# Output gate of a four-layer triangle kernel: stacked high and low halves, products of 128x64 and 64x64 instead of 128x128

## The chip, the cores and the metric

One core of one Trainium2 chip runs the whole program. The metric is the device time of one execution in microseconds. Engines are named as in the profile: PE (TensorE, the matrix products), PEld (the loading of PE's weights), DVE (VectorE), ACT (ScalarE), POOL (GpSimd), SP (SyncE, which issues most DMAs).

## The reference

x has 1 x 256 x 256 tokens of 64 channels. Four layers follow one another, each of this form (the names of layer 3):

```python
x = x + _L3_conv_ref(_gn(x), ...)
# in a layer
xn = _layernorm(x, ln_in_g, ln_in_b)
left = jax.nn.sigmoid(xn @ Wlg + blg) * (xn @ Wl + bl)
right = jax.nn.sigmoid(xn @ Wrg + brg) * (xn @ Wr + br)
out = jnp.einsum('bkic,bkjc->bijc', left, right)
out = jax.nn.sigmoid(xn @ Wog + bog) * (_layernorm(out, ln_out_g, ln_out_b) @ Wo + bo)
```

Layers 0 and 1 multiply by the output gate before the product with the output weights, layers 2 and 3 behind it. The change concerns `sigmoid(xn @ Wog + bog)`, the output gate.

## The kernel before

Tokens are handled in pairs: the 128 partitions hold the 64 channels of two tokens, one of each side of the image. A chunk is 2048 pairs, a tile 512 pairs; a layer has 16 chunks or 64 tiles. A layer runs in stages: `norm` centers and scales x, splits it into a high and a low half in fp16 and stores both to DRAM (XH or XHA); `project` and `contract` run twice, for half of the hidden channels each, with the weights' high and low halves in `halves_of_w`; `finish` normalizes the product, applies the output gate and the output weights and adds x. Every engine's instructions are written out in order by hand, and semaphores tie the engines together.

XH and XHA hold four blocks of 64 channels: block 0 is the high half of side 0, block 1 its low half, block 2 the low half of side 1, block 3 its high half. In `finish`, `load_xh` (L996) brings both halves of a chunk: one buffer with the high halves of both sides (blocks 0 and 3), one with the low halves (blocks 1 and 2); channel c of side s lies in partition 2c + s.

`fold(number)` prepares a layer's weights: DVE scales them, PE projects them (`project_pe`, L336), DVE splits them into `whigh` and `wlow` of 128 x 320, and makes from the gate's 64 columns the two matrices `wog` of 128x128, in which row 2c + s holds the weights of channel c in the 64 columns of side s and zeros in the others. The rows of channels run 0 to 63 and again 0 to 63 in `whigh` except for the gate's columns, which are brought into the order 2c + s by `by_row` and `by_channel`. The fold of layer 0 runs in the entry stage, those of layers 1 to 3 within the first contraction of the layer before.

On PE a finish repeats for each tile t: `turn` (four transposes, L1554, which need a normalized chunk and a free bank), `out_gate` (three products with `wog`, L1566: high weights with high x, high weights with low x, low weights with high x, all in fp16 into one bank), and the output projection of an earlier tile in fp32: `project_out` (L1573, one product of 128x128, which the profile shows as two passes) in layers 0 to 2, and in layer 3 `project_pair` (L1584, for every second tile four products of 64x64) and `turn_back` (four transposes, L1594). ACT scales or copies the transposes (L1612, L1616) and applies the sigmoid (L1621); DVE multiplies and adds (L1705, L1712, L1720) and normalizes the next chunk (L1453 to L1458); POOL shares in that (L1665, L1674). Other products that the prediction speaks of: L690 in `norm`, four products of 64x64 with 512 columns; L697 in `norm`, 128x128; L349 in `fold`, one column.

Of the kernel before, what the change touches and what calls it, by code (L numbers as in the profile page):

```python
# [44 lines left out]
F16 = mybir.dt.float16  # L45
ALU = mybir.AluOpType
# [27 lines left out]
K_CENTER, K_MEAN, K_GROUP, K_IDENT, K_DROP, K_LAST, K_SIDE, K_CENTER_OUT, K_END = \  # L74
    0, 128, 256, 384, 512, 640, 768, 770, 898
# [28 lines left out]
def build(nc, x_in, masks, consts, params, out):  # L104
    ctx = ExitStack()
    with ctx:
# [54 lines left out]
        wogs = [[sb(f"wog{i}{part}", [P, P], F16) for part in range(2)] for i in range(2)]  # L161
# [148 lines left out]
        def fold(number):  # L310
# [4 lines left out]
            prm, vec, wog, unscale = prms[number % 2], vector_of(number), wogs[number % 2], unscales[number % 2]  # L315
# [4 lines left out]
            wfold, blast, wout_w, blast_gate, drop_gate, last_gate = \  # L320
                (rings[0][0][:, a:a + n] for a, n in ((0, 320), (320, P), (448, P), (576, P), (704, P), (832, P)))
            wfold, blast, blast_gate, drop_gate, last_gate = \
                (v[0:C, :] for v in (wfold, blast, blast_gate, drop_gate, last_gate))

            def by_channel(v):
                return v.rearrange("p (w c) -> p c w", w=2)

            def by_row(v):
                return v.rearrange("p (c w) -> p c w", w=2)
# [4 lines left out]
            def project_pe(pe):  # L334
                pe.wait_ge(folded.s, folded.n + (6 if late else 5))
                for cols, drop, blast_, last_ in ((slice(0, 256), K(K_DROP, C), blast, K(K_LAST, 1)),  # L336
                                                  (slice(256, 320), drop_gate, blast_gate, last_gate[0:1, :])):
                    pe.matmul(projected_w[:, cols], drop, wfold[:, cols], start=True, stop=False)
                    pe.matmul(projected_w[:, cols], blast_, w_cat[:, cols], start=False, stop=False)
                    last = pe.matmul(projected_w[:, cols], last_, prm[0:1, W_BIAS:W_BIAS + 320][:, cols],  # L340
                                     start=False, stop=True)
                last.then_inc(weights.s, 1)
                if late:
                    pe.matmul(centered_w, K(K_CENTER_OUT), wout_w, start=True, stop=True)
                    pe.matmul(biased_w, w_out, vec(V_OB), start=True, stop=True).then_inc(late_folded.s, 1)
# [13 lines left out]
            def start(dve):  # L359
                dve.tensor_scalar(wfold, w_cat, vec(V_NW, C), None, ALU.mult).then_inc(folded.s, 1)  # L360
                dve.tensor_scalar(blast, K(K_LAST, C), vec(V_NB, C), None, ALU.mult).then_inc(folded.s, 1)
                dve.tensor_scalar(by_row(blast_gate), by_channel(K(K_LAST, C)), vec(V_NB, C), None, ALU.mult) \
                    .then_inc(folded.s, 1)
                dve.tensor_copy(by_row(drop_gate), by_channel(K(K_DROP, C))).then_inc(folded.s, 1)
                dve.tensor_copy(by_row(last_gate), by_channel(K(K_LAST, C))).then_inc(folded.s, 1)
# [19 lines left out]
            def rest(dve):  # L385
# [13 lines left out]
                dve.wait_ge(weights.s, weights.n + 14)  # L399
                for part, w in enumerate((whigh, wlow)):  # L400
                    dve.tensor_tensor(wog[part][:, :].rearrange("p (s h) -> p h s", s=2),
                                      w[:, 256:320].unsqueeze(2).broadcast_to([P, C, 2]),
                                      kst[:, K_SIDE:K_SIDE + 2].unsqueeze(1).broadcast_to([P, C, 2]),
                                      ALU.mult).then_inc(weights.s, 1)
# [3 lines left out]
        def advance_fold(number):  # L408
            advance((weights, 16), (folded, 5))
# [586 lines left out]
        def load_xh(sp, layer, homes, c):  # L996
            ut, vb = at(c)
            for part in range(2):
                buf = homes.xh[c % len(homes.xh)][part]
# [840 lines left out]
```

## Time and profile before

| | us |
|---|---|
| three runs, median (lowest to highest) | 2086.19 (2081.47 to 2086.61) |
| the profiled execution | 2083.57 |
| its span on the core | 2081.8 |
| PE busy in the span | 1857.6 |
| DVE busy | 1693.1 |
| ACT busy | 1585.0 |
| POOL busy | 602.0 |

Busy times are means over stages with different limits, so they do not say what one stage waits for. Ends of matrix products are modelled and overlap the next start; the distance from start to start is what a product takes in a stream.

### The profile page before, as it was taken

The page shows a single profiled execution, that of the slowest core. Times are in us where ns is not written, and L with a number is a line of the kernel's source. Part 1 is how long each engine was busy: PE and PEld are TensorE (multiplying, and loading weights), DVE is VectorE, ACT ScalarE, POOL GpSimd, SP SyncE. Part 2 cuts the span into 40 slices and gives each one's busy share as a digit, 9 for nine tenths or more (in the row PEclk, how much of TensorE's full clock was granted, in tenths as well). Part 3 has the DMA queues.
Part 4 walks back from the last instruction along what each step waited for, and adds up shares of the span by engine and source line. Part 5 has one row for each costly group of instructions (what it writes and reads, how often), then busy time and mean ns, then how long its engine had stood idle before and what let it go on. Part 6 is the DMA issues. An engine that isn't in the chain of part 4 may idle for free. (4 is left out here: it accounts for less than half of the span.)

```text
span 2081.8 us, 44989 instructions
## 1 busy us (share of the span) xinstructions
PE 1857.6 (89%) x14620; PEld 1249.0 (60%) x14620; DVE 1693.1 (81%) x2717; ACT 1585.0 (76%) x2204; POOL 602.0 (29%) x579
## 2 busy tenths in 40 slices
PE   5798979789888999989989899999997989999998
PEld 4324959555422777855632498987552248878554
DVE  6799989989689868778969896988775987777775
ACT  4698969769899657658989884876888976676676
POOL 1001919265200000016500290741871000000655
PEclk8899989999999999999999999999999999999999
DMA  9599938289789838269979984926997994864897
GB/s 395 226 314 298 250 82 242 81 306 358 306 268 332 301 122 295 69 242 384 418 251 313 280 220 127 282 77 252 392 419 250 311 321 165 273 204 152 298 366 316
DMA packets 297398, 549.55 MB, mean 264 GB/s; under 512 B 14768, under 2 KB 170416, under 8 KB 273712
## 3 DMA queue, kind: packets, MB, share of 16 engines
q1 hardware_dynamic: 295680, 538.38, 74.7%
q10 hardware_dynamic: 1584, 9.51, 1.1%
q8 instruction: 69, 1.13, 0.2%
q14 instruction: 65, 0.53, 0.1%
HBM read 371.67 MB, written 176.16 MB: 263 GB/s over the span
## 5 line engine op out<-in xcount | busy, mean ns | idle before, releaser
L1665 POOL TENSOR_TENSOR LR<-LR,sum 128x2048 f32<-128x2048 f32 x30 | 136.6, 4552 | 512.1 <-DVE LR L1458 512.1
L1674 POOL TENSOR_TENSOR LR<-LR 128x512 f32<-128x512 f32 x96 | 136.5, 1444 | 484.7 <-DVE LR L1720 468.9
L697 PE MATMUL bank<-LR,kst 128*128 128x512 f32 x512 | 252.5, 616 | 8.9 <-ACT LR L719 6.6
L897 POOL TENSOR_TENSOR msgs<-sigs,mask_sb 128x256 f32<-128x256 f32 x192 | 129.3, 689 | 393.0 <-ACT sigs L871 389.5
L1554 PEld LDWEIGHTS bank<-kst,LR 128*128 128x128 f32 x1024 | 152.0, 193 | 110.5 <-issue 89.3
L1566 PE MATMUL bank<-LR,wog 128*128 128x512 f16 x768 | 213.8, 388 | 4.8 <-ACT msgs L1621 4.0
L697 PEld LDWEIGHTS bank<-LR,kst 128*128 128x128 f32 x512 | 86.9, 189 | 178.9 <-issue 172.7
L1039 PE MATMUL bank<-LR 128*128 128x256 f32 x768 | 169.6, 383 | 7.0 <-DVE LR L936 4.2
L1554 PE MATMUL bank<-kst,LR 128*128 128x128 f32 x1024 | 161.5, 282 | 15.6 <-ACT sigs L1616 8.6
L1297 PE MATMUL bank<-LR 128*128 128x256 f32 x768 | 166.6, 379 | 7.0 <-DVE LR L936 4.2
L1039 PEld LDWEIGHTS bank<-LR 128*128 128x128 f32 x768 | 146.4, 192 | 27.4 <-DVE LR L936 4.6
L1297 PEld LDWEIGHTS bank<-LR 128*128 128x128 f32 x768 | 145.7, 190 | 27.2 <-DVE LR L936 4.6
L719 ACT ACTIVATE LR<-bank,epsx 128x1024 f32<-128x1024 f32 x128 | 142.7, 1115 | 24.9 <-PE bank L697 21.5
L713 ACT ACTIVATE LR<-bank,small 128x1024 f32<-128x1024 f32 x128 | 140.6, 1099 | 17.3 <-PE bank L690 17.2
L833 PE MATMUL bank<-whigh,kept 128*128 128x128 f16 x1024 | 134.6, 230 | 8.8 <-DVE LR L925 8.5
L723 ACT ACTIVATE LR<-LR 128x1024 f32<-128x1024 f32 x128 | 135.3, 1057 | 4.1
L833 PEld LDWEIGHTS bank<-whigh,kept 128*128 128x128 f16 x1024 | 130.6, 150 | 10.0 <-DVE LR L925 9.7
L690 PE MATMUL bank<-LR,cen 64*64 64x512 f32 x752 | 108.0, 650 | 30.2 <-DVE squares L739 13.9
L833 PE MATMUL bank<-wlow,kept 128*128 128x128 f16 x1024 | 134.1, 230 | 0.0
L871 ACT ACTIVATE sigs<-bank,small 128x256 f32<-128x256 f32 x256 | 120.1, 477 | 16.8 <-PE bank L833 10.9
L833 PEld LDWEIGHTS bank<-wlow,kept 128*128 128x128 f16 x1024 | 130.9, 150 | 0.0
L1612 ACT ACTIVATE bank<-bank,prm 128x512 f32<-128x512 f32 x128 | 96.8, 756 | 42.0 <-PE bank L1554 40.4
(234 smaller groups left out, 4785.0 us busy)
## 6 DMA issues: line engine op xcount, KB each, us to landing
LR<-XT SPq DMA_DIRECT2D x89, 1024.0 KB, 9.0
XT<-LR SPq DMA_DIRECT2D x47, 1024.0 KB, 8.4
kept<-XH SPq DMA_DIRECT2D x64, 512.0 KB, 6.0
LR<-XH SPq DMA_DIRECT2D x64, 512.0 KB, 6.5
kept<-XHA SPq DMA_DIRECT2D x64, 512.0 KB, 5.0
LR<-XHA SPq DMA_DIRECT2D x64, 512.0 KB, 6.6
OS<-kept SPq DMA_DIRECT2D x12, 2048.0 KB, 8.3
LR<-OS SPq DMA_DIRECT2D x48, 512.0 KB, 10.3
```

Of the source, the lines that this page charges most:

```text
L697: last = pe.matmul(banks[3][:, u * BANK:(u + 1) * BANK], K(K_MEAN), sq[t % 3][:, u * BANK:(u + 1) * BANK], start=True, stop=True)
L713: act.activation(sq[t % 3], banks[(t + 1) % 3][:, :], ACT.Square, bias=cb).then_inc(squared.s, 1)
L719: act.activation(lnv[t % 2], banks[3][:, :], ACT.Ln, bias=epsx[:, :], scale=1.0 / X_SCALE ** 2).then_inc(logged.s, 1)
L723: act.activation(rs[t % 3], lnv[t % 2], ACT.Exp, scale=-0.5).then_inc(rooted.s, 1)
L833: last = pe.matmul(bank(g)[:, j * P:(j + 1) * P], tokens(h, g // 4, g % 4, j, slice(0, P)), w[:, half * P:(half + 1) * P], start=part == 0 ...
L897: pool.tensor_tensor(msg[g], sig[g], mask_sb[:, kt, bass.ds(m, 4)].unsqueeze(1).broadcast_to([P, C, 4]), ALU.mult).then_inc(gates_masked.s, 1)
L1039: last = pe.matmul(banks[e % 3][:, c * N:(c + 1) * N], src[:, kt, off_a + ch, ut * P:(ut + 1) * P], src[:, kt, off_b + ch, :], start=kt == ...
L1297: last = pe.matmul(banks[e % 3][:, c * N:(c + 1) * N], src[:, kt, off_a + 4 * g + c, ut * P:(ut + 1) * P], src[:, kt, off_b + 4 * g + c, : ...
L1554: last = pe.transpose(by_token(turn_bank(t))[:, :, j, :], n_t[c % len(nrm)][:, :, 4 * q + j], K(K_IDENT))
L1566: last = pe.matmul(bank(2 + t % 2), wog[w][:, :], pair_cols(x, q) if k_is_b else by_b(x, q), start=(w, part) == (0, 0), stop=w == 1)
L1665: pool.tensor_tensor(v, v, token(sum2, c, C), ALU.mult).then_inc(normalized.s, 1)
L1674: pool.tensor_tensor(by_b(x_of(c), q) if end else by_token_cols(x_of(c), q), by_token(gated[t % 4]), by_token_cols(xi[c % len(xi)], q), AL ...
```

## The change

The two buffers that `load_xh` fills now hold one side each: the high half in 64 partitions and the low half in the other 64 (side 0: high, low; side 1: low, high). The gate is made from `whigh` and `wlow` directly. For each side, one product takes the 64 gate columns of `whigh` over all 128 rows, which sums high weights with high x and with low x; one product takes 64 rows of `wlow` with the 64 high rows of x. The sides write the lower and the upper 64 partitions of the same bank. `wog`, its two DVE products, the column K_SIDE of the constants and the rearranged gate columns of the fold are gone; `project_pe` has three products of 320 columns instead of three of 256 and three of 64.

```diff
             def project_pe(pe):
-                pe.wait_ge(folded.s, folded.n + (6 if late else 5))
-                for cols, drop, blast_, last_ in ((slice(0, 256), K(K_DROP, C), blast, K(K_LAST, 1)),
-                                                  (slice(256, 320), drop_gate, blast_gate, last_gate[0:1, :])):
-                    pe.matmul(projected_w[:, cols], drop, wfold[:, cols], start=True, stop=False)
-                    pe.matmul(projected_w[:, cols], blast_, w_cat[:, cols], start=False, stop=False)
-                    last = pe.matmul(projected_w[:, cols], last_, prm[0:1, W_BIAS:W_BIAS + 320][:, cols],
-                                     start=False, stop=True)
-                last.then_inc(weights.s, 1)
+                pe.wait_ge(folded.s, folded.n + (3 if late else 2))
+                pe.matmul(projected_w, K(K_DROP, C), wfold, start=True, stop=False)
+                pe.matmul(projected_w, blast, w_cat, start=False, stop=False)
+                pe.matmul(projected_w, K(K_LAST, 1), prm[0:1, W_BIAS:W_BIAS + 320],
+                          start=False, stop=True).then_inc(weights.s, 1)
...
-                dve.tensor_scalar(by_row(blast_gate), by_channel(K(K_LAST, C)), vec(V_NB, C), None, ALU.mult) \
-                    .then_inc(folded.s, 1)
-                dve.tensor_copy(by_row(drop_gate), by_channel(K(K_DROP, C))).then_inc(folded.s, 1)
-                dve.tensor_copy(by_row(last_gate), by_channel(K(K_LAST, C))).then_inc(folded.s, 1)
...
-                dve.wait_ge(weights.s, weights.n + 14)
-                for part, w in enumerate((whigh, wlow)):
-                    dve.tensor_tensor(wog[part][:, :].rearrange("p (s h) -> p h s", s=2),
-                                      w[:, 256:320].unsqueeze(2).broadcast_to([P, C, 2]),
-                                      kst[:, K_SIDE:K_SIDE + 2].unsqueeze(1).broadcast_to([P, C, 2]),
-                                      ALU.mult).then_inc(weights.s, 1)
...
         def load_xh(sp, layer, homes, c):
             ut, vb = at(c)
-            for part in range(2):
-                buf = homes.xh[c % len(homes.xh)][part]
-                blocks = slice(0, 4, 3) if part == 0 else slice(1, 3)
+            for side, buf in enumerate(homes.xh[c % len(homes.xh)]):
                 if layer["k_is_b"]:
-                    sp.dma_start(buf, XH[ut, blocks, :, vb, :, :].rearrange("s c g f -> c s (g f)")) \
-                        .then_inc(loaded_xh[c % 4].s, 16)
+                    rows = XH[ut, 2 * side:2 * side + 2, :, vb, :, :].rearrange("w c g f -> (w c) (g f)")
                 else:
-                    sp.dma_start(buf, XHA[blocks, :, ut, 16 * vb:16 * vb + 16, :].rearrange("s c j a -> c s (j a)")) \
-                        .then_inc(loaded_xh[c % 4].s, 16)
+                    rows = XHA[2 * side:2 * side + 2, :, ut, 16 * vb:16 * vb + 16, :].rearrange("w c j a -> (w c) (j a)")
+                sp.dma_start(buf, rows).then_inc(loaded_xh[c % 4].s, 16)
...
+            gate_high, gate_low = (w[:, 256:320] for w in halves_of_w[number % 2])
...
-                    for w, part in ((0, 0), (0, 1), (1, 0)):
-                        x = xh[c % len(xh)][part]
-                        last = pe.matmul(bank(2 + t % 2), wog[w][:, :], pair_cols(x, q) if k_is_b else by_b(x, q),
-                                         start=(w, part) == (0, 0), stop=w == 1)
+                    xs = [pair_cols(x, q) if k_is_b else by_b(x, q) for x in xh[c % len(xh)]]
+                    sides = [slice(C * side, C * side + C) for side in range(2)]
+                    for rows, x in zip(sides, xs):
+                        pe.matmul(bank(2 + t % 2)[rows, :], gate_high, x, start=True, stop=False)
+                    for rows, x in zip(sides, xs):
+                        last = pe.matmul(bank(2 + t % 2)[rows, :], gate_low[rows, :], x[rows], start=False, stop=True)
                     last.then_inc(gate_projected.s, 1)
```

The order of the instructions on SP, ACT and POOL is the same but for the shapes of the loads. On PE, in the finish of layer 0, the rows of two tiles stood like this before (the sizes are those of the output; LR is the arena that holds the chunks of x):

```order
L1554 MATMUL bank<-kst,LR 128x8x16 x4
L1566 MATMUL bank<-LR,wog 128x512 x3
L1573 MATMUL bank<-squares,prm 128x512
L1554 MATMUL bank<-kst,LR 128x8x16 x4
L1566 MATMUL bank<-LR,wog 128x512 x3
L1573 MATMUL bank<-squares,prm 128x512
```

The same place on PE in the changed kernel:

```order
L1530 MATMUL bank<-kst,LR 128x8x16 x4
L1543 MATMUL bank<-LR,whigh 64x512 x2
L1545 MATMUL bank<-LR,wlow 64x512 x2
L1551 MATMUL bank<-squares,prm 128x512
L1530 MATMUL bank<-kst,LR 128x8x16 x4
L1543 MATMUL bank<-LR,whigh 64x512 x2
L1545 MATMUL bank<-LR,wlow 64x512 x2
L1551 MATMUL bank<-squares,prm 128x512
```

Three products of one shape between the transposes and the projection have become two pairs of two other shapes; nothing else moved.

On PE in the finish of layer 3, where the projection is of 64x64 already, two tiles before:

```order
L1554 MATMUL bank<-kst,LR 128x8x16 x4
L1566 MATMUL bank<-LR,wog 128x512 x3
L1594 MATMUL bank<-kst,LR 128x128 x4
L1554 MATMUL bank<-kst,LR 128x8x16 x4
L1566 MATMUL bank<-LR,wog 128x512 x3
L1584 MATMUL bank<-sigs,wout_c 64x512 x4
L1594 MATMUL bank<-kst,LR 128x128 x4
```

The same two tiles in the changed kernel:

```order
L1530 MATMUL bank<-kst,LR 128x8x16 x4
L1543 MATMUL bank<-LR,whigh 64x512 x2
L1545 MATMUL bank<-LR,wlow 64x512 x2
L1572 MATMUL bank<-kst,LR 128x128 x4
L1530 MATMUL bank<-kst,LR 128x8x16 x4
L1543 MATMUL bank<-LR,whigh 64x512 x2
L1545 MATMUL bank<-LR,wlow 64x512 x2
L1562 MATMUL bank<-sigs,wout_c 64x512 x4
L1572 MATMUL bank<-kst,LR 128x128 x4
```

In every second tile the low pair now stands directly ahead of the projection, in the other tiles ahead of the transposes back.

On PE in the fold within the first contraction of layer 1, before (L1039 is the contraction):

```order
L1039 MATMUL bank<-LR 128x256 x32
L338 MATMUL bank<-sigs,kst 128x256
L339 MATMUL bank<-prm,sigs 128x256
L340 MATMUL bank<-prm,kst 128x256
L338 MATMUL bank<-sigs 128x64
L339 MATMUL bank<-prm,sigs 128x64
L340 MATMUL bank<-prm,sigs 128x64
L344 MATMUL bank<-sigs,kst 128x128
```

The same place in the changed kernel:

```order
L1014 MATMUL bank<-LR 128x256 x32
L327 MATMUL bank<-sigs,kst 128x320
L328 MATMUL bank<-prm,sigs 128x320
L329 MATMUL bank<-prm,kst 128x320
L332 MATMUL bank<-sigs,kst 128x128
```

The second group of three is gone and the first is wider.

## Rows read from the trace of the kernel before

**Rows 1.** The four finishes, a stretch each; columns in the first row.

```profile
core 0: us, PE busy (x) PEld busy (x) DVE busy (x) ACT busy (x) POOL busy (x), PEclk, DMA share, GB/s
419.00:557.00 138.00, 130.08 (x576) 77.82 (x576) 119.29 (x224) 118.25 (x166) 74.76 (x22) 0.97 0.86 326
...
910.00:1056.00 146.00, 130.92 (x576) 77.19 (x576) 126.93 (x235) 121.90 (x170) 74.78 (x22) 0.96 0.89 352
...
1435.00:1572.00 137.00, 131.19 (x583) 76.89 (x582) 102.88 (x172) 113.35 (x168) 99.81 (x71) 0.99 0.96 377
...
1919.00:2082.00 163.00, 144.39 (x965) 85.59 (x964) 112.19 (x137) 111.48 (x200) 92.08 (x71) 0.95 0.84 321
```

**Rows 2.** Timeline of PE, first finish: start us, duration us, line, operation, count.

```profile
473.98 0.61 PE L1554 MATMUL bank<-kst,LR 128*128 128x128 f32 x4
474.42 0.81 PE L1566 MATMUL bank<-LR,wog 128*128 128x512 f16 x3
475.07 1.02 PE L1573 MATMUL bank<-squares,prm 128*128 128x512 f32 x2
475.93 0.61 PE L1554 MATMUL bank<-kst,LR 128*128 128x128 f32 x4
```

**Rows 3.** Timeline of PE, third finish.

```profile
1516.60 0.81 PE L1566 MATMUL bank<-LR,wog 128*128 128x512 f16 x3
1517.38 1.10 PE L1573 MATMUL bank<-sigs,wout_c 128*128 128x512 f32 x2
```

**Rows 4.** Timelines of PE in the first norm: a stretch of 0.03 us, then more.

```profile
121.50 0.66 PE L690 MATMUL bank<-LR,cen 64*64 64x512 f32 x4 [0.45 <-DVE squares L739]
...
122.52 1.98 PE L697 MATMUL bank<-LR,kst 128*128 128x512 f32 x4
```

**Rows 5.** Timeline of PE, last finish.

```profile
1952.46 0.60 PE L1594 MATMUL bank<-kst,LR 128*128 128x128 f32 x4
...
1953.35 0.81 PE L1566 MATMUL bank<-LR,wog 128*128 128x512 f16 x3
1954.09 1.09 PE L1584 MATMUL bank<-sigs,wout_c 64*64 64x512 f32 x8
1955.11 0.66 PE L1594 MATMUL bank<-kst,LR 128*128 128x128 f32 x4
```

**Rows 6.** Timeline of PE in the entry around L349.

```profile
29.93 0.66 PE L489 MATMUL bank<-kst,LR 128*128 128x128 f32 x4 [3.82 <-POOL LR L466]
30.42 0.27 PE L349 MATMUL bank<-kst,small 128*1 128x128 f32 x1
30.53 0.60 PE L489 MATMUL bank<-kst,LR 128*128 128x128 f32 x4
```

**Rows 7.** Timeline of PE, the fold in layer 2's first contraction.

```profile
1264.24 0.70 PE L338 MATMUL bank<-sigs,kst 64*128 64x256 f32 x2
1264.77 0.59 PE L339 MATMUL bank<-prm,sigs 64*128 64x256 f32 x2
1265.30 0.69 PE L340 MATMUL bank<-prm,kst 1*128 1x256 f32 x2
...
1266.87 0.49 PE L344 MATMUL bank<-sigs,kst 128*128 128x128 f32 x2
```

**Rows 8.** Weight loads by line: count, ns min/median/max, first and last start.

```profile
L349 PEld LDWEIGHTS bank<-kst,small x4: 79/79/84, 30.3 to 1279.0; 128*1 128x1 f32 x4
...
L1566 PEld LDWEIGHTS bank<-LR,wog x768: 95/98/152, 420.6 to 2067.8; 128*128 128x128 f16 x192
...
L1584 PEld LDWEIGHTS bank<-sigs,wout_c x128: 129/132/223, 1928.9 to 2068.4; 64*64 64x64 f32 x128
```

**Rows 9.** Stretches of first contractions; columns as in rows 1.

```profile
743.00:800.00 57.00, 53.40 (x273) 45.29 (x271) 42.24 (x80) 31.04 (x32) 0.00 (x0) 1.00 0.56 185
...
262.00:310.00 48.00, 33.84 (x214) 22.00 (x213) 40.72 (x68) 29.37 (x32) 2.14 (x4) 0.87 0.34 88
```

**Rows 10.** DVE's longer product for the gate's weights, by line.

```profile
L401 DVE TENSOR_TENSOR wog<-wlow,kst x4: 950/956/961, 49.5 to 1297.5; 128x128 f16<-128x128 f16 x4
```

**Rows 11.** DMA issues: count, KB each, us from issue to landing.

```profile
LR<-XH SPq DMA_DIRECT2D x64, 512.0 KB, 6.5
```

More of the change, by code:

```diff
@@ L71 @@
 ]
-K_CENTER, K_MEAN, K_GROUP, K_IDENT, K_DROP, K_LAST, K_SIDE, K_CENTER_OUT, K_END = \
-    0, 128, 256, 384, 512, 640, 768, 770, 898
+K_CENTER, K_MEAN, K_GROUP, K_IDENT, K_DROP, K_LAST, K_CENTER_OUT, K_END = \
+    0, 128, 256, 384, 512, 640, 768, 896
 W_CAT, W_BIAS, W_OUT, W_VEC, W_END = 0, 320, 640, 768, 773
@@ L160, in build @@
         halves_of_w = [[sb(f"w{name}{i}", [P, 320], F16) for name in ("high", "low")] for i in range(2)]
-        wogs = [[sb(f"wog{i}{part}", [P, P], F16) for part in range(2)] for i in range(2)]
         cen = sb("cen", [P, P])
@@ L310, in fold @@
         def fold(number):
-            prm, vec, wog, unscale = prms[number % 2], vector_of(number), wogs[number % 2], unscales[number % 2]
+            prm, vec, unscale = prms[number % 2], vector_of(number), unscales[number % 2]
             whigh, wlow = halves_of_w[number % 2]
@@ L319, in fold @@
             most, scale = small[:, 8:9], small[:, 10:11]
[L320 to L329, printed above, removed]
+            wfold, blast, wout_w = (rings[0][0][:, a:a + n] for a, n in ((0, 320), (320, P), (448, P)))
+            wfold, blast = (v[0:C, :] for v in (wfold, blast))
             wproj, magnitudes = rings[1][0][:, 0:320], rings[1][0][:, 320:640]
@@ L398, in rest @@
                 dve.tensor_tensor(wlow[:, :], wproj, whigh[:, :], ALU.subtract).then_inc(weights.s, 1)
-                dve.wait_ge(weights.s, weights.n + 14)
-                for part, w in enumerate((whigh, wlow)):
-                    dve.tensor_tensor(wog[part][:, :].rearrange("p (s h) -> p h s", s=2),
-                                      w[:, 256:320].unsqueeze(2).broadcast_to([P, C, 2]),
-                                      kst[:, K_SIDE:K_SIDE + 2].unsqueeze(1).broadcast_to([P, C, 2]),
-                                      ALU.mult).then_inc(weights.s, 1)
             return project_pe, turn_pe, spread_pe, on_act, start, copy, greatest, row, rest
         def advance_fold(number):
-            advance((weights, 16), (folded, 5))
+            advance((weights, 14), (folded, 2))
             if not LAYERS[number]["gate_first"]:
@@ L1470, in finish @@
             consumed = mean_off if gate_first else normalized
-            vec, wog, unscale, bias_c = vector_of(number), wogs[number % 2], unscales[number % 2], bias_cs[number % 2]
+            vec, unscale, bias_c = vector_of(number), unscales[number % 2], bias_cs[number % 2]
+            gate_high, gate_low = (w[:, 256:320] for w in halves_of_w[number % 2])
             w_out = prms[number % 2][:, W_OUT:W_OUT + P] if gate_first else wout_cs[number % 2][:, :]
@@ L1774, in constants @@
     k[:, K_LAST:K_LAST + P] = 1 / C
-    k[:, K_SIDE:K_SIDE + 2] = np.arange(P)[:, None] % 2 == np.arange(2)[None, :]
     return k
```

## Prediction

> **What bounds the kernel now.** I read the four finishes first, because the change sits there: the table of stretches [rows 1] gives PE 130.1 of 138 us in the first, 130.9 of 146 in the second, 131.2 of 137 in the third and 144.4 of 163 in the last, at a granted clock of 0.95 to 1.00. DVE and ACT are busy 103 to 127 us in the first three. A busy share alone does not say who sets the pace, so I went to the timeline of PE in the first finish [rows 2]. The reader is to take differences of the starts there, since ends are modelled. One tile goes: four transposes at 473.98, three gate products at 474.42, the out projection (two passes, since it is fp32) at 475.07, the next tile's transposes at 475.93. That is 0.44 + 0.65 + 0.86 = 1.95 us, with each item starting exactly when the one before has streamed: a gate product takes 0.65 / 3 = 0.216 us, a pass of the out projection 0.43. 64 such tiles make 125 of the some 131 us in which PE works through a finish. So PE sets the pace in the finishes, and what the change does to PE's tile is what it does to the time. DVE at 119.3 / 64 = 1.86 us a tile and ACT at 118.3 / 64 = 1.85 us stand close behind [rows 1].
>
> In the third finish PE is late once in four tiles: from the gate at 1516.60 to the projection at 1517.38 are 0.78 us, not 0.65 [rows 3]; about 0.2 us of PE's time is lost there in each chunk.
>
> **What is removed and added in a finish.** Removed: 3 gate products of 128x128, 0.65 us a tile. Added: 2 products of 128x64 (the high pair) and 2 of 64x64 (the low pair). The questions are whether the two of a pair run side by side, and what it costs to change the shape in which the array is used.
>
> *Side by side.* The nearest row is L690, which sends four 64x64 products to the four quadrants. In a stretch of 0.03 us all four have started, and together they last 0.66 us, of which one alone is 0.64 [rows 4]. Two of these four read the same 64 rows and write the two halves of one bank, as the high pair does with 128 rows. I take each pair as one slot of 0.22 us. The bound from the other side is one after another: 0.43 us for a pair.
>
> *Changing the shape.* In the last finish, a gate product set starts at 1953.35 and so has streamed at 1954.00; the 64x64 projection behind it starts at 1954.09 [rows 5]: 0.09 us lost on going from 128 to 64 rows. Going back, L1584 takes from 1954.09 to 1955.11, 1.02 us: two passes are 0.86, its own weights 0.05 (below), leaving 0.1 for the way back [rows 5]. The fold shows the same for 64 rows to 1: L339 starts at 1264.77, two passes of 256 columns (0.215 each) end at 1265.20, and L340 starts at 1265.30 [rows 7]. What is lost further is the load of the first weights, which otherwise lies under the product before. After the way back, L697's four products take 1.98 us [rows 4]; from [rows 2] (1.02 for two, one pass 0.43) they would take 1.88, so 0.10 us for 128 fp32 columns. For 64 columns in fp32 I read 132 ns against the 79 of a one-column load: 0.05 us; for 128 columns in fp16 98 against 79 or 84: 0.015 us [rows 6, 8]. The low pair loads 64 fp16 columns, of which there is no row: 0.015 and 0.05 are the bounds, and I take 0.03.
>
> *Changing the columns alone.* From the transposes (128x128) to the high pair (128x64) only the columns change. The nearest row is L349, 128 rows by one column, among transposes: the four transposes of 29.93 last 0.66, so the last of them started at 0.27 before 30.59, at 30.32; L349 starts at 30.42 and the next transpose at 30.53 [rows 6], the ordinary step of 0.11 us on both sides. So I put this change at nothing; the other bound is that it costs as much as a change of rows, 0.09 + 0.03. The Trainium skill (TensorEngine Tiling (Array Packing), Key Properties) says that every change of the tiling mode drains the engine; by that the high pair would pay too and a tile would come to 2.18 us rather than 2.06. The rows agree with it for changes of rows and not for this one.
>
> *The tile after:* transposes 0.44, high pair 0.22, to 64 rows 0.09, low pair 0.22 + 0.03, back to 128 rows 0.09, projection 0.86 + 0.10: 2.05 to 2.06 us. Against 1.95 that is **0.11 us more**: the slot saved (0.43 for two pairs instead of 0.65) is worth less than the two changes of rows with the loads that they expose (0.31). 64 tiles make 7.0 us a finish. PE's waits in the first two finishes, which come from DVE and ACT that fall behind, shrink a little: 1 us each. In the third, half of the 0.2 us per chunk goes: 16 x 0.1 = 1.6. So +6.0, +6.0 and +5.4 us.
>
> *The last finish* differs: its projection is 64x64 already and stands behind every second gate. There the low pair is in the projection's shape. Odd tile before: 0.65 + 0.09 + 0.05 = 0.79; after: 0.22 + 0.09 + 0.25 = 0.56, 0.23 less; the way back to the transposes is paid as now. Even tile: before 0.65; after 0.22 + 0.09 + 0.25 + 0.09 + 0.06 (first transposes' weights: 0.66 rather than 0.60 for four) = 0.71, 0.06 more. Per two tiles 0.17 less, 32 times 5.4 us; other engines end some waits there, so I take **-4.5** (bounds 0 and -5.4).
>
> **The fold** loses three products and five DVE instructions in each of four places. On PE it now takes from 1264.24 to 1266.87, 2.63 us [rows 7]. After: six passes of 320 columns (0.215 x 320 / 256 = 0.27 each) 1.61, two exposed loads 0.20, two changes of rows 0.18: 1.99 us, 0.6 less. In the second and third layer's first contraction PE sets the pace (53.4 of 57 us busy [rows 9]): -0.6 each. In the first layer's contraction DVE is busier (40.7 of 48 us [rows 9]); there the two products that made the gate's weights, the longer 0.95 us [rows 10], and three small ones go, some 2 us of DVE: between 0 and -2, I take -1. In the entry the fold lies under the load of x: 0. Sum -2.2. In the two PE-bound contractions the DVE instructions have cover (42.2 of 57 us busy); without cover they would give 2 us more each.
>
> **The loads** of XH keep their count, bytes (2 x 512 KB a chunk) and rows of 4 KB; only which partition gets which row changes. They land in 6.5 us [rows 11], under the 7.8 us of a chunk's four tiles, and are issued at least one chunk ahead: 0. They would matter only if a landing came near 8 us.
>
> **Sum.** +6.0 + 6.0 + 5.4 - 4.5 - 2.2 = +10.7 us. The profiled execution took 2083.57 us (its span 2081.8 and 1.8 around it), which gives 2094.3; the median of the three runs is 2086.19, 2.6 above it, and gives 2096.9. I say **2096**. Its own bounds: +2 (the low pair's load at 0.015, waits that shrink twice as much, the last finish at -5.4, the fold at -4) to +25 (load at 0.05, nothing absorbed, the last finish at 0): 2086 to 2110.
>
> **Rivals.**
> 1. *The change of columns drains as well* (the bound above): 0.12 us more in each of 256 tiles, some 29 us after absorption: 2125. Against it stand L349's steps of 0.11; for it, that L349 has one column at the array's edge and needs no second half. 0.15.
> 2. *The low pair runs one after the other*, since its two products lie in different rows and write one bank. In L690 and L1584 different rows always go to different banks, so no row excludes it. 0.21 us more in 256 tiles: 2083.6 + 10.7 + 53 = 2147. The Trainium skill (TensorEngine Tiling (Array Packing), Gotcha 1: PSUM Pressure) says that different row tiles cannot use one bank at the same time; but these two write different partitions of it. 0.12.
> 3. *Faster: the way back costs nothing*, because the projection's weights are loaded beside the low pair, whose two products leave half of the array free. Then 0.19 of the 0.31 goes, a tile takes 1.87 and DVE and ACT at 1.86 hold it near 1.90: -0.05 x 192 = -10, the last finish -9, the fold -2: 2062 to 2065. The point from which it decides: the two changes together must cost under 0.2 us, not 0.31. L1584 to L1594 and L690 to L697 both pay. 0.07.
> 4. *No change that can be told*: DVE and ACT's stalls, 1.86 of 1.95 us away, swallow most of the 0.11: +2 to +4, 2086 to 2090. 0.08.
>
> The forecast itself has 0.58. What a measurement of this kernel tells from no change is about 0.3%, 6.3 us. Of the forecast's 0.58 I put 0.45 above that line and 0.13 within. Slower: 0.45 + 0.15 + 0.12 = 0.72; same: 0.13 + 0.08 = 0.21; faster: 0.07. The range 2084 to 2130 holds the forecast, rivals 1 and 4: 0.81.
>
> **What would show it.** In the first three finishes tiles of PE 2.05 to 2.07 us apart; the two products of each pair starting within 0.01 us; 0.09 us between the high pair's end and the low pair, and again before the projection, whose two passes take 0.96; in the last finish two tiles in 4.07 instead of 4.24; the fold at 2.0 us on PE. I am wrong if a tile comes out at 1.95 or below (the changes of rows overlap), at 2.18 (columns drain) or at 2.27 (a pair in sequence).

## The result, and the profile after

The changed kernel takes 2106.24 us (median of four runs, 2103.32 to 2108.96) where the kernel before took 2085.31 beside it: a ratio of 1.0095, 95% interval 1.0078 to 1.0112. A second set on another occasion gave 1.0070 (1.0050 to 1.0089). So it is slower by 0.5 to 1.1%, 10 to 23 us. The forecast, 2096, lies 0.5% above before: right in sign and at the low end in size. That it lies so near is luck: as the runs show, it is the sum of errors of opposite sign.

The four finishes of the changed kernel in the table of stretches, cut at each finish's first transpose and last product (columns as in [rows 1], whose stretches are 2 to 7 us longer than the finishes):

```profile
core 0: us, PE busy (x) PEld busy (x) DVE busy (x) ACT busy (x) POOL busy (x), PEclk, DMA share, GB/s
417.70:560.30 142.60, 141.32 (x640) 71.56 (x640) 118.09 (x221) 117.60 (x164) 74.34 (x22) 0.99 0.85 308
919.90:1071.30 151.40, 143.61 (x640) 71.97 (x640) 125.21 (x233) 119.79 (x167) 74.25 (x22) 0.97 0.85 335
1450.80:1596.00 145.20, 142.33 (x641) 72.08 (x639) 101.34 (x167) 113.88 (x165) 97.24 (x69) 0.98 0.89 350
1945.00:2101.80 156.80, 144.61 (x1025) 82.54 (x1023) 111.28 (x136) 113.44 (x199) 92.32 (x71) 0.95 0.85 323
```

PE is now busy 141.3 of 142.6 us in the first. Cut in the same way the four took 136.0, 143.4, 134.0 and 156.5 us before: +6.6, +8.0, +11.2 and +0.3. The second profile has 142.6, 151.5, 145.2 and 156.8, so these stand. The stretches ahead of the four finishes scatter more: 419.9, 355.4, 381.5 and 349.6 us before, 417.7, 359.7, 379.6 and 349.0 in the first profile after, 417.1, 356.9, 376.3 and 349.0 in the second.

The timeline of PE in the first finish, where [rows 2] had 473.98, 474.42, 475.07, 475.93:

```profile
473.94 0.61 PE L1530 MATMUL bank<-kst,LR 128*128 128x128 f32 x4
474.48 0.41 PE L1543 MATMUL bank<-LR,whigh 128*64 128x512 f16 x2
474.82 0.40 PE L1545 MATMUL bank<-LR,wlow 64*64 64x512 f16 x2
475.15 1.12 PE L1551 MATMUL bank<-squares,prm 128*128 128x512 f32 x2
476.11 0.61 PE L1530 MATMUL bank<-kst,LR 128*128 128x128 f32 x4
```

Take differences of starts again. From tile to tile it is 2.17 us, where 1.95 stood before and 2.05 to 2.06 was forecast. The transposes take 0.54 instead of 0.44: this is the loss on the change of columns that the prediction put at nothing. The high pair lasts 0.34 to the low pair's start, the low pair 0.33 to the projection, the projection 0.96 as forecast. The two products of a pair start 3 to 4 ns apart in all 256 tiles of the profile.

In the last finish, where [rows 5] stood:

```profile
1995.04 0.41 PE L1543 MATMUL bank<-LR,whigh 128*64 128x512 f16 x2
1995.38 0.40 PE L1545 MATMUL bank<-LR,wlow 64*64 64x512 f16 x2
1995.71 0.66 PE L1572 MATMUL bank<-kst,LR 128*128 128x128 f32 x4
1996.20 0.61 PE L1530 MATMUL bank<-kst,LR 128*128 128x128 f32 x4
1996.75 0.41 PE L1543 MATMUL bank<-LR,whigh 128*64 128x512 f16 x2
1997.09 0.40 PE L1545 MATMUL bank<-LR,wlow 64*64 64x512 f16 x2
1997.10 1.25 PE L1562 MATMUL bank<-squares,wout_c 64*64 64x512 f32 x8
1998.28 0.65 PE L1572 MATMUL bank<-kst,LR 128*128 128x128 f32 x4
1998.77 0.61 PE L1530 MATMUL bank<-kst,LR 128*128 128x128 f32 x4
1999.31 0.41 PE L1543 MATMUL bank<-LR,whigh 128*64 128x512 f16 x2
```

Two tiles now take 1999.31 - 1995.04 = 4.27 us (before 4.24, forecast 4.07). The projection in 64x64 starts 0.01 us behind the low pair, so there is no loss between equal shapes, as forecast; but each tile pays 0.09 us between its transposes and the high pair.

The fold on PE, answering to [rows 7]:

```profile
1276.91 0.80 PE L327 MATMUL bank<-sigs,kst 64*128 64x320 f32 x2
1277.56 0.70 PE L328 MATMUL bank<-prm,sigs 64*128 64x320 f32 x2
1278.18 0.80 PE L329 MATMUL bank<-prm,kst 1*128 1x320 f32 x2
1278.91 0.49 PE L332 MATMUL bank<-sigs,kst 128*128 128x128 f32 x2
```

From 1276.91 to 1278.91 are 2.00 us: forecast 1.99.

### The profile page after: what moved, and what is told of

Read it like the earlier page. It is cut to its first block and busy times, and to the rows that moved or that the text cites. A ratio compares the mean times of both kernels' runs of the same rounds, so it can differ in the third digit from the quotient of the medians.

```text
span 2107.2 us, 45433 instructions
## 1 busy us (share of the span) xinstructions
PE 1896.4 (90%) x14852; PEld 1231.0 (58%) x14852; DVE 1686.8 (80%) x2697; ACT 1588.1 (75%) x2204; POOL 600.4 (28%) x579
## 5 line engine op out<-in xcount | busy, mean ns | idle before, releaser
L1643 POOL TENSOR_TENSOR LR<-LR,sum 128x2048 f32<-128x2048 f32 x30 | 136.5, 4550 | 530.0 <-DVE LR L1433 530.0
L697 ACT ACTIVATE LR<-bank,epsx 128x1024 f32<-128x1024 f32 x128 | 142.6, 1114 | 25.3 <-PE bank L675 21.9
L811 PE MATMUL bank<-whigh,kept 128*128 128x128 f16 x1024 | 133.4, 229 | 7.9 <-DVE LR L903 7.7
L849 ACT ACTIVATE sigs<-bank,small 128x256 f32<-128x256 f32 x256 | 119.5, 475 | 17.4 <-PE bank L811 11.9
L849 ACT ACTIVATE squares<-bank,small 128x256 f32<-128x256 f32 x256 | 119.9, 478 | 9.0 <-PE bank L811 3.8
```

Of the source, the lines that this page charges most:

```text
L697: act.activation(lnv[t % 2], banks[3][:, :], ACT.Ln, bias=epsx[:, :], scale=1.0 / X_SCALE ** 2).then_inc(logged.s, 1)
L811: last = pe.matmul(bank(g)[:, j * P:(j + 1) * P], tokens(h, g // 4, g % 4, j, slice(0, P)), w[:, half * P:(half + 1) * P], start=part == 0 ...
L849: act.activation(sig[g], bank(g).rearrange("p (m c) -> p c m", m=4)[:, C:, :], ACT.Sigmoid, scale=unscale).then_inc(gates_ready.s, 1)
L1643: pool.tensor_tensor(v, v, token(sum2, c, C), ALU.mult).then_inc(normalized.s, 1)
```

## Experiments

Line numbers differ from kernel to kernel; the operands and shapes in a row tell which product it is. Finish times are cut as above, from each kernel's profiled execution; sets run at different times stand beside their own runs of before, so ratios are compared.

**1. Is it PE's tile alone?** The kernel before, with one more product of 128x128 in each tile of layers 0 to 2.

```diff
                     for w, part in ((0, 0), (0, 1), (1, 0)):
                         x = xh[c % len(xh)][part]
+                        if not end and (w, part) == (0, 0):
+                            pe.matmul(bank(2 + t % 2), wog[w][:, :], pair_cols(x, q) if k_is_b else by_b(x, q),
+                                      start=True, stop=True)
```

> The kernel before with a fourth gate product of 128x128 in every tile of the first three finishes (the first product is made twice, the second time over the first). Nothing else of the change is in it. Theory: the changed kernel is longer in the first three finishes only because a tile is 0.22 us longer on PE (2.17 instead of 1.95), and the other engines' stalls swallow part of 64 x 0.22 = 14 us in each. A fourth product adds 0.216 us, so tiles stand 2.17 us apart and the three finishes grow by the same 6 to 11 us each, some 25 in all: 2110 us. Rival: part of the loss comes from elsewhere, the new loads or the order in which the sides become ready; then this kernel stays clearly under 2106. Second rival: nothing is swallowed here, 192 x 0.216 = 41: 2126.

Measured: 2111.8 us, ratio 1.0106 (1.0088 to 1.0124); finishes 142.8, 151.4, 143.8, 155.5 us. A tile on the timeline:

```profile
474.76 0.61 PE L1554 MATMUL bank<-kst,LR 128*128 128x128 f32 x4
475.20 0.38 PE L1567 MATMUL bank<-LR,wog 128*128 128x512 f16 x1
475.42 0.81 PE L1569 MATMUL bank<-LR,wog 128*128 128x512 f16 x3
476.07 1.02 PE L1576 MATMUL bank<-sigs,prm 128*128 128x512 f32 x2
476.93 0.61 PE L1554 MATMUL bank<-kst,LR 128*128 128x128 f32 x4
```

Tiles 2.17 us apart, with no pair, no new load and no new fold, give the first two finishes of the changed kernel within 0.2 us and the third within 1.4. (The third is 145.2 us in both profiles of the changed kernel, but 143.8, as here, in experiment 3, whose finishes have the same instructions.) The finishes' loss is PE's tile; loads, ACT and the order of the sides have no part that can be told.

**2. The last finish alone.** Layers 0 to 2 as before, the change only in layer 3 (its fold, loads and `out_gate`, chosen by `number == 3`).

> The change in the fold, the loads and the finish of layer 3 alone. Theory: the way from the transposes to the high pair drains (0.09 us) here as well, once a tile, which eats the 0.17 us that were forecast for two tiles; two tiles come to 4.27 instead of 4.24 us, and the fold of one layer gives back 0.6: 2085 to 2087 us, no difference from before that can be told. Rival, the term of the prediction: 4.07 us for two tiles, -4.5: 2081.

Measured: 2086.8 us, ratio 1.0000 (0.9985 to 1.0014); the last finish 156.7 us (before 156.5). The -4.5 of the prediction would have been 0.9978, outside the interval.

**3. The fold.** The changed kernel with the removed work put back: the separate group of products for 64 columns, and, with results that nothing uses, three small DVE instructions and two DVE products like those that made `wog`.

> The changed kernel, with the fold's removed work put back without use: three products of 64 columns beside three of 256, three small DVE instructions, and the two DVE products of 128x128. Theory: the fold is worth 2.2 us, 0.6 in the second and third layer's contraction and 1 in the first: 2108 us. Rival: other work hides all of it: 2106. Second rival: it is worth the full 2 us of DVE wherever it stands: 2112.

Measured: 2112.01 us, ratio 1.0114 (1.0093 to 1.0136), against 1.0095 and 1.0070 of the changed kernel: +0.2 to +0.4%, 4 to 9 us; its interval overlaps that of the first set (up to 1.0112) and lies just above that of the second (up to 1.0089). In the profiles the stretch up to the first finish is 420.6 us with the work put back, 417.7 and 417.1 without and 419.9 before: some 3 us, where 1 was forecast. The other profiles bear this out: 419.9 to 422.9 us in the four kernels with the old fold there, 416.7 to 419.2 in nine of the ten profiles with the new one (422.4 in the tenth, `mixed`). The later contractions are not told apart (378.5 with it in layer 2, 379.6 and 376.3 without). All sets together give an estimate: take what a kernel's time changed against before (by its ratio), less what its four finishes changed in its profile. What is left lies outside the finishes: -1.4, +1.1 and -1.1 us in `before_plus`, `last_only` and `old_fold`, which have the old fold in three or four layers, and -2.3 to -11.4, in the mean -5.9, in the eight sets with the new one. So the sign holds, and the fold is worth some 5 us, about twice the forecast; how that divides among the layers is open.

**4. One change of shape less.** The changed kernel with `wlow`'s gate columns padded with zeros to 128 rows for each side, so that all four products are 128x64.

```diff
+                for side, pad in enumerate(pads[number % 2]):
+                    own, other = (slice(C * k, C * k + C) for k in (side, 1 - side))
+                    dve.tensor_copy(pad[own, :], wlow[own, 256:320]).then_inc(weights.s, 1)
+                    dve.tensor_scalar(pad[other, :], wlow[other, 256:320], 0.0, None, ALU.mult).then_inc(weights.s, 1)
...
-                    for rows, x in zip(sides, xs):
-                        last = pe.matmul(bank(2 + t % 2)[rows, :], gate_low[rows, :], x[rows], start=False, stop=True)
+                    for rows, x, pad in zip(sides, xs, pads[number % 2]):
+                        last = pe.matmul(bank(2 + t % 2)[rows, :], pad[:, :], x, start=False, stop=True)
```

> The changed kernel, with the low weights of each side padded with zeros to 128 rows, so that the low pair is 128x64 like the high pair; the fold gets four small DVE instructions for it. Theory: every change of shape, of columns alone too, costs 0.09 us and leaves the next weights' load uncovered. One of the three changes of a tile goes: from the high pair to the low 0.216 us instead of 0.333, from the low pair to the projection 0.33 as before, a tile 2.06 instead of 2.18. In the last finish the projection pays the change instead: two tiles 4.18. With some 0.6 of the gross gain left, 2090 us (2086 to 2094). Rival: only a change of rows drains on the way back, so the step from the low pair to the projection falls to 0.22 too and a tile to 1.95: 2078 us. Second rival: the cost sits in the pairs and not in the changes; 2.18 and 2106.

Measured: 2087.74 us, ratio 0.9994 (0.9984 to 1.0005); finishes 138.2, 146.8, 136.5, 153.9. The timeline:

```profile
472.72 0.61 PE L1536 MATMUL bank<-kst,LR 128*128 128x128 f32 x4
473.26 0.41 PE L1549 MATMUL bank<-LR,whigh 128*64 128x512 f16 x2
473.50 0.38 PE L1551 MATMUL bank<-LR,pad 128*64 128x512 f16 x2
473.81 1.13 PE L1557 MATMUL bank<-squares,prm 128*128 128x512 f32 x2
474.77 0.49 PE L1536 MATMUL bank<-kst,LR 128*128 128x128 f32 x3
```

2.05 us a tile: from the high to the low pair 0.24, that is 0.02 beyond the product although the shape stays; from the low pair to the projection 0.31, of which 0.216 is the product. So a change of columns alone costs 0.09 us on the way back too, and the rival that it is free there falls. This kernel is also the test of the prediction's absorption: it has the tile that was forecast for the change, and its first three finishes grow by 2.2, 3.4 and 2.5 us, not by 6.0, 6.0 and 5.4.

**5. Why [rows 6] misled: transposition or number of columns?** The changed kernel with one more instruction between a tile's second and third transpose, a different one in each of three tiles, and none in the fourth.

```diff
                     for j in range(4):
+                        if j == 2 and t % 4 == 0:
+                            pe.transpose(by_token(turn_bank(t))[0:1, :, 3, :], small[:, 8:9], K(K_IDENT))
+                        if j == 2 and t % 4 == 1:
+                            pe.matmul(by_token(turn_bank(t))[0:1, :, 3, :], small[:, 8:9], K(K_IDENT), start=True, stop=True)
+                        if j == 2 and t % 4 == 2:
+                            pe.transpose(by_token(turn_bank(t))[0:C, :, 3, :], K(K_MEAN)[:, 0:C], K(K_IDENT))
                         last = pe.transpose(by_token(turn_bank(t))[:, :, j, :],
```

> The changed kernel, with one more instruction between the second and the third transpose of a tile, its result written over by the fourth transpose: in one tile of four a transposition of one column (the form that showed no loss in the entry before the change), in the next a one-column fp32 product (two passes), in the third a transposition of 64 columns, in the fourth none. To be read is the step from the transpose before to it and from it to the one behind: 0.11 without a drain, 0.20 with one. Theory A, a change to 32 columns or fewer does not drain: the one-column forms 0.11 on both sides, the 64 columns 0.20. Theory B, transpositions do not drain whatever their columns: 0.11 in the first and third form, 0.20 around the product. Theory C, only a step beside a wait hid it in the entry: 0.20 in all three.

Measured (one execution, 2145.89 us). The timeline of three tiles around the added instruction, which is the one on L1531, L1533 or L1535:

```profile
436.11 0.38 PE L1536 MATMUL bank<-kst,LR 128*128 128x128 f32 x2
436.33 0.27 PE L1531 MATMUL bank<-kst,small 128*1 128x128 f32 x1
436.44 0.39 PE L1536 MATMUL bank<-kst,LR 128*128 128x128 f32 x2
...
438.39 0.38 PE L1536 MATMUL bank<-kst,LR 128*128 128x128 f32 x2
438.71 0.38 PE L1533 MATMUL bank<-kst,small 128*1 128x128 f32 x2
439.02 0.49 PE L1536 MATMUL bank<-kst,LR 128*128 128x128 f32 x2
...
441.07 0.38 PE L1536 MATMUL bank<-kst,LR 128*128 128x128 f32 x2
441.29 0.27 PE L1535 MATMUL bank<-kst 128*64 128x128 f32 x1
441.40 0.39 PE L1536 MATMUL bank<-kst,LR 128*128 128x128 f32 x2
```

Two transposes take 0.22 us. The transposition of one column starts 0.22 behind the first of them and is left after 0.11: no loss. The transposition of 64 columns the same. The one-column product starts after 0.32, and its two passes and the way out take 0.31, where two steps of 0.11 would make 0.22: 0.10 lost on each side. So theory B: fp32 transpositions pay nothing, whatever their columns; a product pays, even with one column. L349 in [rows 6] is a transposition. The Trainium skill (TensorEngine Tiling (Array Packing), Tile-to-Partition Mapping, Restrictions) says that tiling the columns disables the transposing mode for fp32 input; by that a narrow fp32 transposition is no change of mode at all, and these steps agree. That this is the mechanism, the runs do not show by themselves.

**6. Narrower tiles.** The high pair as four products of 128x32.

```diff
-                    for rows, x in zip(sides, xs):
-                        pe.matmul(bank(2 + t % 2)[rows, :], gate_high, x, start=True, stop=False)
+                    for k in range(4):
+                        pe.matmul(bank(2 + t % 2)[32 * k:32 * k + 32, :], gate_high[:, 32 * (k % 2):32 * (k % 2) + 32],
+                                  xs[k // 2], start=True, stop=False)
```

> The changed kernel, with the high pair made as four products of 128x32 in place of two of 128x64. Theory 1, every change of columns drains, to 32 as to 64: the step from the last transpose to the first of them stays 0.206 us, the four start within 0.02 us, the step to the low pair stays 0.33, time as the changed kernel, 2106. Theory 2, 32 columns do not drain, as the one-column instruction in the entry did not: 0.113, a tile 2.08, some 2095. Theory 3, the four do not run side by side: a tile 2.39 or more, above 2120.

Measured (one execution): 2104.6 us; from the transposes' last to the first product 0.207 us in the median of 64 tiles, the four 3 ns apart, 0.32 to the low pair. A tile on the timeline:

```profile
473.17 0.61 PE L1530 MATMUL bank<-kst,LR 128*128 128x128 f32 x4
473.71 0.40 PE L1543 MATMUL bank<-LR,whigh 128*32 128x512 f16 x4
474.04 0.40 PE L1546 MATMUL bank<-LR,wlow 64*64 64x512 f16 x2
```

Theory 1: 32 columns pay as 64 do.

**7. Fewer changes by making two gates together.** At every odd t the products of tiles t - 1 and t stand behind t's transposes: high, high, low, low (`two_tiles`), and with the padded low weights in layers 0 to 2 (`two_tiles_padded`).

```diff
+                    if t % 2 == 0:
+                        return
...
+                    for k, xs in enumerate(both):
+                        for rows, x in zip(sides, xs):
+                            pe.matmul(bank(2 + k)[rows, :], gate_high, x, start=True, stop=False)
+                    for k, xs in enumerate(both):
+                        for side, (rows, x) in enumerate(zip(sides, xs)):
+                            last = pe.matmul(bank(2 + k)[rows, :], gate_low[rows, :], x[rows], start=False, stop=True)
+                        last.then_inc(gate_projected.s, 1)
```

> The changed kernel, with the gates of two tiles made together behind the transposes of the second: high pair, high pair, low pair, low pair. Theory: each change of shape costs 0.09 us and leaves a load uncovered, whatever stands behind it in the new shape; so the three changes of a tile are paid once for two tiles. Two tiles: transposes 8 x 0.11, the projection of the even one 0.86 without a loss, then 0.206 + 0.216 + 0.333 + 0.216 + 0.330 + 0.533 + 0.429 in the odd one: 3.91 us or 1.96 a tile, as before the change, so the first three finishes take what they took before. In the last finish two tiles take 3.88 instead of 4.24 us, 8 to 11 less. With 2 from the fold: 0.994 of before, 2076 us. Rival: the gate of the even tile now comes a tile later and ACT applies two sigmoids in a row, so the next four products wait for ACT, some tenths every two tiles; then 2088 us or more.

> As the kernel with two gates together, and in layers 0 to 2 the low weights are padded with zeros to 128 rows, so that all eight products of two tiles there are 128x64 (the last layer keeps 64x64 for the low pairs, beside its projection). Theory: two changes instead of three for two tiles: 0.678 + 0.975 + 0.206 + 0.216 + 0.236 + 0.216 + 0.309 + 0.533 + 0.429 = 3.81 us, 1.905 a tile, 2.9 us less than before in 64 tiles, of which half may be seen; 0.992 of before, 2071 us. Rival: DVE and ACT, at 1.85 us a tile, set the pace at such a tile; no less than the kernel without the padding, 0.994.

Measured: 2133.75 us, 1.0218 (1.0191 to 1.0246), and 2126.56 us, 1.0186 (1.0161 to 1.0210), where 0.994 and 0.992 were expected; finishes 150.9, 159.7, 148.4, 161.5 and 147.1, 155.8, 147.3, 161.0. The rival of the first decided, the wait for ACT; the padding still takes 1 to 4 us off each of the first three finishes. PE of the first of them, in its first finish:

```profile
501.26 0.61 PE L1530 MATMUL bank<-kst,LR 128*128 128x128 f32 x4
502.47 0.62 PE L1548 MATMUL bank<-LR,whigh 128*64 128x512 f16 x4 [0.61 <-ACT squares L1605]
503.03 0.62 PE L1551 MATMUL bank<-LR,wlow 64*64 64x512 f16 x4
...
506.38 0.62 PE L1548 MATMUL bank<-LR,whigh 128*64 128x512 f16 x4
506.94 0.62 PE L1551 MATMUL bank<-LR,wlow 64*64 64x512 f16 x4
```

and ACT in the same place:

```profile
503.47 0.69 ACT L1605 ACTIVATE msgs<-bank,small 128x512 f32<-128x512 f32 x1 [0.50 <-PE bank L1551]
504.06 0.74 ACT L1596 ACTIVATE bank<-bank,prm 128x512 f32<-128x512 f32 x1
504.72 0.69 ACT L1605 ACTIVATE msgs<-bank,small 128x512 f32<-128x512 f32 x1
505.29 0.76 ACT L1596 ACTIVATE bank<-bank,prm 128x512 f32<-128x512 f32 x1
507.38 0.69 ACT L1605 ACTIVATE squares<-bank,small 128x512 f32<-128x512 f32 x1 [1.34 <-PE bank L1551]
```

Where nothing waits, two tiles take 506.38 - 502.47 = 3.91 us, as worked out. But PE waits 0.61 us at 502.47 for a sigmoid (L1605) that frees a gate bank, and ACT waits 0.50 and 1.34 us for the gates (L1551): the two engines wait for each other in turn. In the first finish PE's rows show 10.0 us of waits for ACT ahead of the gates, where the kernel before had 1.5 in its first finish.

**8. The two gates a tile earlier.** On top of `two_tiles_padded`. Order in odd steps: transposes, projection, gates of t and t + 1; in the last finish low pairs ahead of the high pairs, beside the projection (`next_pair`); this order in the last finish alone, on top of experiment 4 (`next_pair_last`).

> As the kernel with two gates together and padding, but the gates of two tiles (this one and the next) are made behind the projection of every odd tile, a tile ahead of where they stood, so that the sigmoids that free their two banks lie a projection and a set of transposes back; in the last finish the order is projection (64x64), low pairs (64x64), high pairs. Theory: it was the wait for ACT that cost the 39 to 45 us of the two kernels that gated two tiles behind the transposes of the second, and not PE's own steps, which came out as worked out. Without the wait two tiles take 3.75 us in the first three finishes (1.88 a tile) and 3.86 in the last (before 4.24): with half of the 4.5 us of each finish absorbed -7, the last -8 to -11, the fold -2: 0.991 of before, 2071 us. Rival: ACT has two sigmoids to make in a row wherever the gates stand, waits once for the gates and PE once for ACT: 2110 or more.

> The kernel with padded low weights (2.06 us a tile in the first three finishes, 8 us above before), and in the last finish alone the order projection, two low pairs, two high pairs for every two tiles. Theory: the last finish goes from 153.9 to some 146 us: 2080, 0.996 of before. Rival: in the last finish POOL and ACT set the pace once PE is shorter: 2087, no change from the padded kernel.

Measured: 2099.06 us, 1.0056 (1.0035 to 1.0076), finishes 134.1, 146.2, 133.4 and 175.5; and 2109.83 us, 1.0106 (1.0089 to 1.0122), last finish 175.5 again. Half of the theory held: the first three finishes are 10 to 14 us shorter than in `two_tiles_padded`. Its gain against before did not come: two tiles take 3.82 us in the median of the first two finishes and 3.80 in the third instead of 3.75, and these finishes change by -1.9, +2.8 and -0.6 us, where -7 in sum was expected. In the last finish, 19 us longer than before instead of 8 to 11 shorter, PE waits for ACT as the rival of `next_pair` has it, and `next_pair_last` misses both its theory (2080) and its rival (2087). The waits (groups of PE there: busy time and mean of one, then the idle time before them and what ended it):

```profile
L1536 PE MATMUL bank<-kst,LR 128*128 128x128 f32 x256 | 43.6, 296 | 12.3 <-ACT sigs L1609 8.5 <-ACT squares L1609 3.8
...
L1555 PE MATMUL bank<-LR,wlow 64*64 64x512 f16 x128 | 20.6, 394 | 15.2 <-ACT msgs L1614 9.0 <-ACT squares L1614 6.2
```

15.2 us of waits for ACT stand ahead of the low pairs and 12.3 ahead of the transposes: the sigmoids (L1614) and the scaling of the transposes (L1609) are late there. ACT is not short of time, with 110 us busy in 175; it stands idle itself ahead of its copy of what PE turns back:

```profile
L1621 ACT ACTIVATE LR<-bank 128x512 f32<-128x512 f32 x63 | 37.9, 603 | 61.2 <-PE bank L1587 61.2
```

Before, these waits were 40.6 us. So in this order the two engines hold each other up; which of the waits begins it was not shown.

**9. The parts that were good, together.** Layers 0 to 2 as in `next_pair`, the last finish as in experiment 4; and the changed kernel once more beside it.

> Layers 0 to 2 as in the kernel that makes the gates of two tiles behind every odd tile's projection (its first three finishes took 134.1, 146.2 and 133.4 us), the last finish as in the kernel with padded low weights (153.9 us, where two gates together took 175.5 and the kernel before 156.5). Theory: the stages add up, so that kernel's 2099 less 21.6: 2077 to 2078 us, 0.996 of before. Rival: the stages before a finish vary by as much from run to run, and nothing is left that can be told from before: 2083 to 2087.

> The changed kernel once more, beside the last one on one chip. Theory: between the finish of layer 0 and that of layer 1 its first profile shows 359.7 us and that of before 355.4, though nothing of the change lies there but one fold; if that is the spread of single executions, a second profile lies elsewhere between 355 and 361, and the ratio to before stays at 1.008 to 1.011. Rival: the new fold costs there, 359 to 360 again.

Measured: `mixed` 2080.66 us, 0.9966 (0.9954 to 0.9979), finishes 134.0, 146.2, 132.7, 153.5: the stages add up, and this version is faster than both kernels, by 0.3% against before. Of that the last finish gives 3.0 us and the first three together 0.5; the rest, some 3.5, lies outside the finishes, where the fold is. The changed kernel gave 2102.48 us, 1.0070 (1.0050 to 1.0089), a little under the expected 1.008, with 356.9 us between its first two finishes: the 359.7 of its first profile was spread, not the fold (`before_plus`, with the old fold, has 360.8 there).

## Why the prediction was right in sign and off in size

- *Side by side: right.* The low pair's two products read different rows and write different partitions of one bank, and start 3 ns apart; the projection stands 0.33 us behind them, where one after the other would make over 0.43. Rival 2 is refuted. The Trainium skill (TensorEngine Tiling (Array Packing), Gotcha 1: PSUM Pressure) has it that different row tiles cannot use one bank at the same time; here they do, on different partitions of it, and the measurement decides.
- *Changing the shape in rows: right.* From the high to the low pair 0.333 us, forecast 0.22 + 0.09 + 0.03; from the low pair through the projection 0.33 + 0.53 + 0.43 = 1.29, forecast 0.22 + 0.09 + 0.96 = 1.27. With the way back paid, rival 3 is refuted too.
- *"Changing the columns alone ... So I put this change at nothing": the step that failed.* It costs 0.093 us (0.207 instead of 0.113); with 0.02 more from the low pair to the projection a tile is 2.17, against 2.18 in rival 1, the bound named there. By the prediction's own sign of being wrong (a tile at 2.18), rival 1, given 0.15, had the mechanism. The Trainium skill's rule (TensorEngine Tiling (Array Packing), Key Properties), that every change of mode drains, agrees with all products here. The row was read for its shape and not for its operation (experiment 5).
- *"PE's waits ... shrink a little: 1 us each": mis-sized.* With the forecast's own tile the finishes grew by 2.2, 3.4 and 2.5 us (experiment 4). Of 7 us more work in a finish, 4.8, 3.6 and 4.5 went into waits that were there already. One can see them melt: taking each step between PE's products that exceeds its median by over 0.06 us, the excess sums to some 11 us before, 6 with padded weights and 3 in the changed kernel in the first finish, to 18, 15 and 12 in the second and to 7, 4 and 5 in the third. The prediction had the difference between the 138 us of [rows 1] and its 125 us of tiles before it (11 us, since the finish itself is 136.0) and did not ask how much of it a slower PE would fill. Rival 4 named this: of the forecast's 0.11 us a tile, 0.06 to 0.08 was swallowed.
- *The two errors.* Finishes 1 to 3: forecast +17.4; a tile of the forecast's length is worth +8.1 (experiment 4); the 0.11 to 0.12 us a tile beyond it add 17.7; measured +25.8. Rival 1's price of 29 us for 256 tiles was too high for the same reason: some 22 of it are seen (17.7, and 4.8 in the last finish).
- *The last finish, "I take -4.5": failed by the same term.* Two tiles should have gained 0.17 us and pay the change of columns twice, 2 x 0.093 = 0.19: 0.02 to 0.03 more than before, and the finish took 0.3 us more.
- *The fold: right in sign, too small.* Forecast -2.2, estimated from all sets at some -5 (experiment 3); PE's part came as worked out (2.00 us), where the rest lies was not settled. *The loads: right*, PE waits for none of them in the four finishes of either profile.

## What to carry to other kernels

Count the changes of array shape in a loop, in columns as in rows, before counting the slots that smaller products save: here a slot of 0.216 us was bought with three changes of 0.09 us each and the loads of weights that show behind them. Zeros that keep the shape can be cheaper than the smaller product (experiment 4), and products of one shape belong together as long as the engine that frees their banks is not made to wait (experiments 7 to 9). And price a longer stage against its idle time: here stages with 7 to 18 us of waits gave back a half to two thirds of 7 us.

## What the runs showed of the hardware

- Every change of shape between products took 0.09 us or a little more: from transposes of 128x128 to products of 128x64 or 128x32 (0.207 instead of 0.113), to one column (0.205 instead of 0.11), from 128x64 back to 128x128 (0.309 instead of 0.216). From 128x64 to 64x64 it was 0.117 (0.333) and from there to 128x128 0.114 (0.330), of which 0.02 also shows between two pairs of 128x64 (0.237). The first pass of the fp32 projection behind a change takes 0.533 us instead of 0.429. fp32 transpositions of one or 64 columns among those of 128 took no more than the usual 0.11.
- Behind equal shapes in other quadrants there is no loss: two of the four products of L1562 start 0.01 us after the low pair, and the other two 0.23 us later, about when the low pair has streamed. By the code the low pair holds two of the four quadrants; that the later two are those for these, the trace does not say. The four last 1.18 us from 1997.10 to 1998.28, where [rows 5] had 1.02.
- Four products of 128x32 and pairs of either kind start 3 ns apart, also where two row tiles write different partitions of one bank.
